# Scores of local attention as three products of split q and k

### What does this kernel compute?

```python
h = shift_token(x)
q, k, v = jnp.split(h @ wqkv, 3, axis=-1)
q, k, v = (to_heads(q), to_heads(k), to_heads(v))
q = l2norm(q) * qs
k = l2norm(k) * ksc
q, k = rotary_xpos(q, k)
...
bq = q.reshape(b, h, w, WINDOW, d) * QK_SCALE
...
bk, bv = (look_around(bk), look_around(bv))
...
sim = jnp.einsum('bhwid,bhwjd->bhwij', bq, bk)
mask = (i < j) | (i > j + WINDOW) | (j == -1)
sim = jnp.where(mask, -jnp.finfo(sim.dtype).max, sim)
attn = jax.nn.softmax(sim, axis=-1)
out = jnp.einsum('bhwij,bhwjd->bhwid', attn, bv)
...
x = x + o @ wo
```

### What does the change do?

The scores of a pair of heads are now formed together: instead of one fp32 product for each head, three fp32r products for each (high with high, high with low, low with high), alternating between the two heads, whose q and k lie on rows 0 to 63 and 64 to 127. The copies of the transposed q and k become two: ScalarE writes a high part, then VectorE subtracts it from the bank and writes the low part, and only then is the bank free. Some groups stand in other steps. To make room for the split q and k, several tiles move into the staging memory of the weights and into a new tile `early`; with it some waits on memory change.

```diff
-    ORDER = [(0, "Tq1"), (1, "q2"), (3, "v2"), (4, "Tk1"), (5, "k2"), (7, "q3"), (9, "k3"), (9, "Tq2"),
-             (11, "Tk2"), (12, "v3"), (13, "Ti0"), (18, "Tq3"), (19, "o0"), (20, "Tk3"), (21, "Ti1"),
-             (22, "Th0'"), (22, "Th1'"), (25, "Th2'"), (26, "Th3'"), (26, "q0'"), (27, "k0'"), (30, "Ti2"),
-             (31, "o1"), (31, "q1'"), (33, "Tq0'"), (33, "Tk0'"), (34, "v0'"), (35, "Ti3"), (36, "k1'"),
-             (40, "v1'"), (41, "o2"), (41, "o3")]
+    ORDER = [(0, "Tq1"), (1, "q2"), (3, "v2"), (3, "Tk1"), (5, "k2"), (6, "Tq2"), (7, "q3"), (9, "k3"),
+             (10, "Tk2"), (10, "v3"), (13, "Ti0"), (16, "Tq3"), (18, "Tk3"), (18, "o0"), (21, "Ti1"),
+             (22, "Th0'"), (22, "Th1'"), (24, "Th2'"), (24, "Th3'"), (26, "q0'"), (27, "o1"), (29, "k0'"),
+             (30, "Ti2"), (31, "Tq0'"), (33, "q1'"), (34, "Ti3"), (35, "v0'"), (35, "Tk0'"), (36, "k1'"),
+             (37, "v1'"), (41, "o2"), (41, "o3")]
...
-        w_raw = shared["stage"][:, :].rearrange("p (m k n) -> p m k n", m=2, k=K)
+        early = sb("early", [P, 12 * KEYS])
+        w_raw = [shared["stage"][:, m * K * D:(m + 1) * K * D].rearrange("p (k n) -> p k n", k=K) for m in range(2)]
+        w_raw += [early[:, m * K * D:(m + 1) * K * D].rearrange("p (k n) -> p k n", k=K) for m in range(2)]
+        score, prob, probT = (early[:, a * 4 * KEYS:(a + 1) * 4 * KEYS].rearrange("p (i n) -> p i n", i=4) for a in range(3))
...
-        raw, square = sb("raw", [P, 2, D]), sb("square", [P, 2, D])
-        rot_cos, rot_sin = sb("rot_cos", [P, 2, D]), sb("rot_sin", [P, 2, D])
+        raw, square, rot_cos, rot_sin = (shared["stage"][:, a * 2 * D:(a + 1) * 2 * D].rearrange("p (m d) -> p m d", m=2)
+                                         for a in range(4))
...
-        qT, kT = sb("qT", [P, K, S]), sb("kT", [P, K, S])
+        qT_hi, qT_lo = sb("qT_hi", [P, K, S], F32R), sb("qT_lo", [P, K, S], F32R)
+        kT_hi, kT_lo = sb("kT_hi", [P, K, S], F32R), sb("kT_lo", [P, K, S], F32R)
...
-                sp.wait_ge(w_lo_done, 4)
+                sp.wait_ge(k_scaled, NS * J)
                 for c in range(2):
                     mlp_weights(sp, shared, w1, w2, layer, c, P, weights_ahead)
...
             def scores(n, i):
-                q, h = i // HEADS, i % HEADS
-                if h == 0:
+                q, m = i // HEADS, i % HEADS // 2
+                if m == 0:
                     if q == 0:
                         wait_read_before(pe, n, "Tk0")
                     else:
                         wait_read(pe, n, f"Tk{q}")
-                pe.wait_ge(low_done, n * ITEMS + (i + 1))
-                rows = slice(DH * (h % 2), DH * (h % 2) + DH)
+                pe.wait_ge(low_done, n * ITEMS + (i + 2))
                 N = keys_of[q]
-                pe.matmul(s_bank[i % 2][:, 0:N], qT[rows, h // 2, q * P:(q + 1) * P],
-                          kT[rows, h // 2, (q + 1) * P - N:(q + 1) * P], start=True, stop=True).then_inc(s_done, 1)
+                terms = [(qT_hi, kT_hi), (qT_hi, kT_lo), (qT_lo, kT_hi)]
+                for a, (q_part, k_part) in enumerate(terms):
+                    for e in range(2):
+                        rows = slice(DH * e, DH * e + DH)
+                        mm = pe.matmul(s_bank[e][:, 0:N], q_part[rows, m, q * P:(q + 1) * P],
+                                       k_part[rows, m, (q + 1) * P - N:(q + 1) * P], start=(a == 0), stop=(a == 2))
+                        if a == 2:
+                            mm.then_inc(s_done, 1)
...
                     if t < ITEMS and t % 2 == 0:
                         scores(n, t)
-                        scores(n, t + 1)
...
                 elif kind in ("Tq", "Tk"):
-                    dst = qT if kind == "Tq" else kT
-                    act.activation(dst[:, :, tile], by_group, ACT.Copy).then_inc(gen_free[g % 2], 1)
+                    dst = qT_hi if kind == "Tq" else kT_hi
+                    act.activation(dst[:, :, tile], by_group, ACT.Copy).then_inc(turned_hi_done, 1)
...
+                elif kind in ("Tq", "Tk"):
+                    tile = slice(j * P, (j + 1) * P)
+                    hi, lo = (qT_hi, qT_lo) if kind == "Tq" else (kT_hi, kT_lo)
+                    dve.wait_ge(turned_hi_done, n * (2 * J) + (2 * j + (1 if kind == "Tq" else 2)))
+                    dve.tensor_tensor(lo[:, :, tile], src[:, :].rearrange("p (k t) -> p k t", k=K),
+                                      hi[:, :, tile].bitcast(FP32), ALU.subtract).then_inc(gen_free[g % 2], 1)
```

More of the change, by code:

```diff
@@ L758, in local_attention_block @@
         hT_hi, hT_lo = sb("hT_hi", [P, K, S + 1], F32R), sb("hT_lo", [P, K, S + 1], F32R)
-        raw, square = sb("raw", [P, 2, D]), sb("square", [P, 2, D])
-        rot_cos, rot_sin = sb("rot_cos", [P, 2, D]), sb("rot_sin", [P, 2, D])
+        raw, square, rot_cos, rot_sin = (shared["stage"][:, a * 2 * D:(a + 1) * 2 * D].rearrange("p (m d) -> p m d", m=2)
+                                         for a in range(4))
         sumsq, rnorm = sb("sumsq", [P, 2, 2 * HEADS]), sb("rnorm", [P, J, 2 * HEADS])
         turned = shared["normal"][:, :, :].rearrange("p (j m) d -> p j m d", j=2)
-        qT, kT = sb("qT", [P, K, S]), sb("kT", [P, K, S])
+        qT_hi, qT_lo = sb("qT_hi", [P, K, S], F32R), sb("qT_lo", [P, K, S], F32R)
+        kT_hi, kT_lo = sb("kT_hi", [P, K, S], F32R), sb("kT_lo", [P, K, S], F32R)
         v = sb("v", [P, J, D])
-        score = sb("score", [P, 4, KEYS])
         low = sb("low", [P, 4])
-        prob, probT = sb("prob", [P, 4, KEYS]), sb("probT", [P, 4, KEYS])
         total, reciprocal, inverse = sb("total", [P, 2, HEADS]), sb("reciprocal", [P, 2, HEADS]), sb("inverse", [P, D])
@@ L773, in local_attention_block @@
         w_in, w_hi_done, w_lo_done = [sem("w_in0"), sem("w_in1")], sem("w_hi_done"), sem("w_lo_done")
+        turned_hi_done = sem("turned_hi_done")
         small_in, tab_done, mask_done, edge_zero = sem("small_in"), sem("tab_done"), sem("mask_done"), sem("edge_zero")
@@ L821, in weights @@
             def weights(m):
-                if m >= 2:
-                    sp.wait_ge(w_lo_done, m - 1)
                 src = wqkv[layer, :, m * D:(m + 1) * D] if m < 3 else wo[layer, :, :]
-                sp.dma_start(w_raw[:, m % 2, :, :], src.rearrange("(k p) n -> p k n", p=P)).then_inc(w_in[m % 2], 16)
+                sp.dma_start(w_raw[m], src.rearrange("(k p) n -> p k n", p=P)).then_inc(w_in[m % 2], 16)
             sp.sem_inc(z_in[0], 16)
@@ L869, in _ @@
             pool.memset(hT_lo[:, :, 0:1].bitcast(FP32), 0.0).then_inc(edge_zero, 1)
-            pool.tensor_scalar(w_hi[:, 0, :, :], w_raw[:, 0, :, :], 1.0, 0.0, ALU.mult, ALU.add).then_inc(w_q_hi_done, 1)
+            pool.tensor_scalar(w_hi[:, 0, :, :], w_raw[0], 1.0, 0.0, ALU.mult, ALU.add).then_inc(w_q_hi_done, 1)
             pool.memset(rows_prev[0:1, 0, :], 0.0).then_inc(edge_zero, 1)
@@ L917, in _ @@
             pool.wait_ge(tab_done, 4)
+            pool.wait_ge(w_lo_done, 2)
             for j in range(2):
@@ L1098, in high_part @@
                 act.wait_ge(w_in[m % 2], 16 * (m // 2 + 1))
-                act.activation(w_hi[:, m, :, :], w_raw[:, m % 2, :, :], ACT.Copy).then_inc(w_hi_done, 1)
+                act.activation(w_hi[:, m, :, :], w_raw[m], ACT.Copy).then_inc(w_hi_done, 1)
             for g, label in enumerate(AHEAD_OF_LOOP):
@@ L1226, in low_part @@
                     dve.wait_ge(w_q_hi_done, 1)
-                dve.tensor_tensor(w_lo[:, m, :, :], w_raw[:, m % 2, :, :], w_hi[:, m, :, :].bitcast(FP32), ALU.subtract)\
+                dve.tensor_tensor(w_lo[:, m, :, :], w_raw[m], w_hi[:, m, :, :].bitcast(FP32), ALU.subtract)\
                    .then_inc(w_lo_done, 1)
@@ L1234, in _ @@
                     low_part(1)
+                    dve.wait_ge(w_lo_done, 2)
                     dve.wait_ge(tab_done, 4)
@@ L1244, in _ @@
             low_part(3)
+            dve.wait_ge(w_lo_done, 4)
             over_sequences(dve, NS, step)
```

### Where does the old version spend its time?

The page is one execution under the profiler, slowest core; times in us unless marked ns, Lnnn a source line. Parts: engine busy times, 40 slices in busy tenths (PEclk is TensorE's granted clock), DMA queues, the critical chain, the costliest instruction groups (busy, mean ns, idle before and its releaser), DMA issues. The chain is left out here.

```text
span 3439.7 us, 54153 instructions
## 1 busy us (share of the span) xinstructions
PE 3317.7 (96%) x18464; PEld 2568.1 (75%) x18464; DVE 1618.6 (47%) x3570; ACT 1259.2 (37%) x3138; POOL 980.1 (28%) x851
## 2 busy tenths in 40 slices
PE   7999998999999989999999999999999899999998
PEld 5777776777777778787888767777777787878886
DVE  4565666555555653233233165555556433233231
ACT  4455455555555511111111155555554111111111
POOL 2121115444444471000000054444443710111110
PEclk9999999999999999999999999999999999999999
DMA  2111221000000130000000110000002311111100
GB/s 89 63 53 47 70 72 63 26 26 26 26 26 26 53 108 31 32 31 31 31 31 18 44 48 26 27 26 26 26 26 56 104 31 31 31 32 31 31 13 13
DMA packets 106005, 137.58 MB, mean 40 GB/s; under 512 B 21994, under 2 KB 50650, under 8 KB 105708
## 3 DMA queue, kind: packets, MB, share of 16 engines
q1 hardware_dynamic: 101100, 125.29, 11.1%
q0 software_dynamic: 4608, 8.39, 1.6%
HBM read 83.33 MB, written 50.33 MB: 39 GB/s over the span
## 5 line engine op out<-in xcount | busy, mean ns | idle before, releaser
L19 PE MATMUL up_mlp<-hT_hi_mlp,w_hi_mlp 128*128 128x512 f32 (+1 forms) x1408 | 552.2, 392 | 12.8 <-DVEq L1545 7.1
L20 PE MATMUL up_mlp<-hT_lo_mlp,w_hi_mlp 128*128 128x512 f32 (+1 forms) x1408 | 549.8, 390 | 0.0
L21 PE MATMUL up_mlp<-hT_hi_mlp,w_lo_mlp 128*128 128x512 f32 (+1 forms) x1408 | 549.6, 390 | 0.0
L1560 DVE SCALAR_TENSOR_TENSOR u_mlp<-up_mlp,b_col_shared,gelu_mlp 128x512 f32<-128x512 f32 (+1 forms) x176 | 132.0, 750 | 874.1 <-ACT gelu_mlp L1494 874.0
L1494 ACT ACTIVATE gelu_mlp<-up_mlp,b_col_shared 128x512 f32<-128x512 f32 (+1 forms) x176 | 121.3, 689 | 986.7 <-PE up_mlp L21 986.6
L1075 ACT ACTIVATE prob_att<-score_att,low_att 128x384 f32<-128x384 f32 (+2 forms) x512 | 273.5, 534 | 246.1 <-DVE low_att L1144 187.7
L1144 DVE CUSTOM_DVE_ANT_0 score_att<-s_bank_att,mask_att,rnorm_att 128x384 f32<-128x384 f32 (+2 forms) x512 | 247.3, 514 | 234.1 <-PE s_bank_att L986 168.6
L897 POOL TENSOR_TENSOR rot_cos_att<-raw_att,tab_att 128x512 f32<-128x512 f32 x128 | 168.2, 1314 | 548.1 <-ACT raw_att L1053 548.0
L19 PE MATMUL gen_att<-w_hi_att,hT_hi_att 128*128 128x512 f32 x768 | 318.2, 414 | 5.7 <-DVE hT_lo_att L1118 3.1
L19 PEld LDWEIGHTS up_mlp<-hT_hi_mlp,w_hi_mlp 128*128 128x128 f32 (+1 forms) x1408 | 260.6, 185 | 79.4 <-DVE hT_lo_mlp L1552 11.0
L21 PEld LDWEIGHTS up_mlp<-hT_hi_mlp,w_lo_mlp 128*128 128x128 f32 (+1 forms) x1408 | 260.7, 185 | 60.5
(11 more groups left out here) (170 smaller groups left out, 6001.6 us busy)
## 6 DMA issues: line engine op xcount, KB each, us to landing
stage_shared<-in_L_ffn_w_dram SPq DMA_DIRECT2D x60, 256.0 KB, 3.5
x_cross<-in_x_dram SPq DMA_DIRECT2D x8, 1024.0 KB, 6.2
out_dram<-x_cross SPq DMA_DIRECT2D x32, 256.0 KB, 2.1
z<-z_cross SPq DMA_DIRECT2D x32, 256.0 KB, 2.1
rows_shared<-z SPq DMA_DIRECT2D x8, 1024.0 KB, 5.7
z_att<-z SPq DMA_DIRECT2D x8, 1024.0 KB
y<-rows_shared SPq DMA_DIRECT2D x32, 256.0 KB, 2.0
y<-z_att SPq DMA_DIRECT2D x32, 256.0 KB, 2.1
```

The lines of the kernel that those rows point to most:

```text
L19: pe.matmul(out, lhs_hi, rhs_hi, start=first, stop=False)
L20: pe.matmul(out, lhs_hi, rhs_lo, start=False, stop=False)
L21: return pe.matmul(out, lhs_lo, rhs_hi, start=False, stop=last)
L1560: dve.scalar_tensor_tensor(out=u[0:r, :], in0=bank[pair_of(p, place(c, last))][0:r, :], scalar=b1_col[0:r, 0, c:c + 1], in1=gelu[0:r, :], ...
```

### How long did it take before?

| | before |
|---|---|
| median of 3 runs | 3437.54 us (3436.91 to 3441.52) |
| profiled execution, its own time | 3441.4 us |
| span of its trace | 3439.7 us |
| TensorE (PE) busy | 3317.7 us, 96% |
| its weight loads (PEld) busy | 2568.1 us, 75% |
| VectorE (DVE) busy | 1618.6 us, 47% |
| ScalarE (ACT) busy | 1259.2 us, 37% |
| GpSimd (POOL) busy | 980.1 us, 28% |
| mean granted clock of TensorE, share of full speed | 0.989 |

### What was predicted before the run?

The prediction took TensorE to bound the kernel where the change acts: 3437.5 us, less 28 for the products of the pairs, plus 6 for new waits, about 3416 us, between 3402 and 3438.

### Did it help?

The kernel now needs 0.67% less time.

| | before | after |
|---|---|---|
| median | 3437.22 us (3435.34 to 3441.52) | 3417.22 us (3413.78 to 3418.65) |
| ratio | | 0.9933, 95% interval 0.9921 to 0.9946 |
| span of the trace | 3439.7 us | 3416.7 us |

The account below looks back on a forecast made before the run.

Parts of the forecast that it names:

- TensorE bounds the attention and every microsecond taken from it counts: Stretch from 1000 to 1140 us: TensorE busy for all 140.00 us, VectorE with 56 us to spare; TensorE's time counts.
- the two heads overlap, as they did before: Score products of a pair: both heads, on different row halves, run side by side; three fp32r rounds replace two fp32.
- six products one after the other: Scores without overlap between heads: 1.21 us per pair at 384 keys, about 70 us more, 3507 us; any slowdown 0.14.
- The prices of a pair: Scores to next matmul: at 384 keys 3 x 0.17 + 0.19 = 0.70 us, 0.15 less; at 256 keys 0.10 less.
- the same slope: Pairs at 128 keys: saving extended from those at 384 and 256 keys, 0.05 us less per pair.
- The 28 us that the products were to remove: All pairs of both layers: 3 us saved at 128 keys, 6 at 256, 19 at 384, all on the path.
- The 6 us allowed for new waits and the new order: Transposed q and k groups: banks held until a second engine has read them, groups in new order; 6 us added.

### Why was the prediction right, and where its terms were not?

The prediction was 3416 us; the kernel takes 3417.22 us, a ratio of 0.9933 (0.9921 to 0.9946) to 3437.22 us before. The main cause: a pair of heads now takes three overlapped rounds of fp32r products in place of two of fp32. With everything else of the change in place but one fp32 product for each head, the kernel took 3433.5 us; the three fp32r products took it to 3417 us. The pairs themselves shrank by 17.6 us between these two traces. That mechanism was predicted. That the sum came within 2 us of the time is in part luck: the gain of the products was put 10 us too high, and a gain of 10 to 13 us from the new places of the groups (the list `ORDER`) was not in the sum.

- That TensorE bounds the attention and every microsecond taken from it counts: right for this change. The attention of both layers fell by 24.0 us of 1392.6 us while pairs of heads took 27.0 us less. It does not hold without end: with two of the three products left out the pairs lost 35.9 us in one layer, but that layer's attention only 26.2 us. Over both layers 25 us were lost again, 11 us of them as more idle time of TensorE, most of it waits for VectorE.
- That the two heads overlap, as they did before: right. In the trace of after each round shows both heads together, and six products one after the other, named as the strongest way to about 3507 us, did not occur. With the products issued head by head the kernel took 3416.7 us, with the same rounds. The Trainium skill, "TensorE: Matmul & The Clock Gate", Part 3 (Packing small matmuls), says that matmuls on different groups of rows run concurrently in the array; the trace agrees, with 0.72 us for six products of 384 columns in three rounds of two, whose starts are 0.28 and 0.17 us apart.
- The prices of a pair: 0.70 us was predicted at 384 keys and 0.72 measured, 0.53 at 256 and 0.55 measured. At 128 keys the step failed: the same slope gave 0.37 us, 0.05 less than before, but a round costs 0.115 us there, about what it costs at 256 keys (0.12), and the pair takes 0.48 us, 0.06 more than before.
- The 28 us that the products were to remove: too much. Between the change with one fp32 product for each head and the change itself the pairs lost 108.4 - 92.3 = 16.1 us at 384 keys where 19 was predicted, 5.4 at 256 where 6 was, and grew by 3.9 at 128 where 3 was to be saved: 17.6 us less in all. Against the kernel before, the pairs shrank by 27.0 us, which looks like the predicted 28. The other 9.4 us come from pairs that ran slowly there: the prediction took 0.85 us from a pair that runs well, but 20 of the 128 pairs at 384 keys took 1.1 us or more. In 16 of these the second head started late, within 0.06 us behind the minimum of VectorE that frees its bank. With the new places alone 2 such pairs were left, the pairs lost 6.6 us and the kernel took 3429 us in place of 3440.
- The 6 us allowed for new waits and the new order: the right size for the split copies, but the picture behind it was wrong. The places are not a risk of the change but a gain, and with the places of before the split copies cost more than the products give. With the split and the old places the kernel took 3508 us, 68 us more than before. There the transposes of q and k for the next sequence stood side by side, both PSUM banks waited for VectorE's second read, TensorE stood idle for 2.94 us seven times in a layer, and its granted clock fell from 1.00 to a mean of 0.61 in the 3.6 us behind the wait. With these transposes apart and only the places up to step 21 old it took 3438 us. By the traces of both layers the places give 13.1 us, the split copies with the moved tiles and waits cost 6.0, and the products give 16.9, added in this order; the whole kernel's times give 10 to 11, 4 to 6 and 16 to 20.

What stays open: what sets the floor of about 0.115 us for a round at 128 keys was not tried. In the pair at 891.00 us of the changed kernel the weight loads of the three rounds start at 891.00, 891.11 and 891.22 us, which would fit a floor set by them; no run separates this. Nor was it settled which of the moved groups gives the half of the 13.1 us that lies outside the pairs, or what of the 6.0 us the copies alone cost.

### What carries over to other kernels?

Compare an fp32 matmul with split products by rounds as the trace spaces them, at each size that occurs: the gain is in the wide products, and the narrow ones can lose. When a second engine has to read a buffer before it is free, look for the place where two such buffers follow each other, and put other work between them; count a wait there with the slower clock behind it. And check the spread of a row's durations before pricing it from its best case: the slow pairs held a wait of the second head that no idle column listed, since the first head's products kept TensorE busy.

### What did the runs show of the hardware?

Matmuls on different halves of the rows did not need to be neighbours in the program. With three products of one head ahead of three of the other, both heads' first products still started before either's second, 0.28 us ahead of it at 384 keys, and the kernel's time was that of the alternating order (3416.7 and 3417.2 us). The Trainium skill, "TensorE: Matmul & The Clock Gate", Part 3 (Packing small matmuls), says that matmuls start and end strictly in program order and are never reordered. This trace does not agree, and the measurement decides: here the second head's first product started ahead of two products of the first head that stand before it in the program. It started 10 ns behind the first head's first product in all 256 pairs, against 3 or 4 ns in the alternating order. The trace shows no more than this depth.

With the change and all old places, an idle time of 2.94 us of TensorE, after it had been busy without a gap, was followed by a stretch at the lower clock level, with matmuls of 512 columns 0.43 us apart in place of 0.23. Fourteen such waits, about 41 us, came with projections of q, k and v that took 294.7 us from start to start in the first layer, where the kernel with only the earlier places old took 281.9 us; the two kernels differ by 70 us. The waits of up to 1.1 us in the latter left the projections about as fast as before the change (281.2 us).
